# Expert tiles in batch order, with the last batch's routing and the combining of pairs placed among them

## The chip, the cores and the metric

One core of a Trainium2 chip runs the whole program. The metric is device time in microseconds (us) of one execution. The engines are TensorE (PE; its weight loads PEld), VectorE (DVE), ScalarE (ACT), GpSimd (POOL) and SyncE (SP), which here only issues transfers; each works through its own queue of instructions in order and waits for the others on semaphores.

## The reference

```python
x = x + gnn(adj, layernorm(x), W, b)          # 8 batches of 1024 tokens of 128 features
x = x + ffn(layernorm(x), gate_w, gate_b, w1, w2, w3)

def gnn(A, X, W, b):
    scores = where(A != 0, -arange(N), -inf)
    vals, idx = top_k(scores, 25)             # the first 25 neighbours of a token
    agg = max over those neighbours of X[idx] (and of 0 where degree <= 25)
    return relu(concat([X, agg]) @ W + b)

def ffn(x, ...):
    probs = softmax(x @ gate_w + gate_b)      # 16 experts
    top_probs, top_idx = top_k(probs, 2); top_probs /= sum(top_probs)
    # sum over the two experts e: top_probs[e] * ((silu(x @ w1[e]) * (x @ w2[e])) @ w3[e])
```

Everything is float32 at the interfaces; the layer norms have no parameters.

## The kernel before

A chunk is 512 tokens, half a batch; there are 16. For each chunk the graph part makes ranks of the neighbours, gathers the first 8 through GpSimd and takes the other 17 by 17 "slots": a one-hot matrix per slot (VectorE or ScalarE), 16 matmuls of 128x512 on TensorE into one of five banks (`slot_product`, line 1131), and a running maximum (`take_max`, line 827). What follows for a chunk (xs and near transposes, GNN product, x1, layer norm, pay rows, logits) is spread over the slots of the next chunk; after both halves of a batch the two best experts are picked (`route_first`), ranks are counted by matmuls (`route_product`), positions are found (`route_second`) and GpSimd scatters the batch's 2048 pay rows, each with its pair number, into `dispatched`, one region per expert (`scatter`). The chunks run as one unrolled chunk, a loop over 7 batches, and one unrolled chunk (`chunks`). For the last chunk the remaining steps stand behind its slots, one after the other, lines 1140 to 1180 on TensorE.

Then come 144 expert tiles of 128 rows. Which rows a tile has is in `tile_i`: 96 tiles (`KNOWN`) are laid out in the last chunk from the full blocks of the first seven batches (`known_counts`, `known_tiles`), 48 behind everything (`rest_tiles`), all sorted by expert. Per tile: SP reads a row number from `tile_i` and loads the rows (`load_rows`, lines 410 to 414); TensorE transposes them (1215), ScalarE evacuates (683), VectorE copies the expert's w1 and w2 to `w_tile` (1066, after a register load, 1060), TensorE makes both hidden products (1229), ScalarE the Silu (688), VectorE the product (1072), TensorE the output product (1238), ScalarE evacuates (693), and GpSimd turns the pair number into an integer (549) and scatters the result into `pair_rows` (558). TensorE's order in step j is: hidden product j+1, output product j-1, transpose j+3; VectorE's: product j+1, register load j+4, copy j+3. Two turns of 12 tiles (`UN`) are unrolled, the others loop, the last is unrolled. Regions are filled up to whole tiles by 16 transfers of zero rows (`fill_up`), two behind each dozen of row loads, eight times.

When all 144 scatters have landed, SP loads the pairs of four token tiles at a time (a quad, 512 KB, `load_pairs`), VectorE adds both experts' rows times their shares to x1 (1109, 1114), and ScalarE's queue stores the quad.

The order of everything is written out by hand. The waits around the change:

```python
sp.wait_ge(s_map, 1)                          # row loads: the first 96 tiles are laid out
sp.wait_ge(s_scat, 2 * (TILES - NB) * 16)     # seven batches are scattered
sp.wait_ge(s_slot, S * NCHUNK)                # one-hot buffers, which the rows reuse, are free
pe.wait_ge(s_map, 2)                          # tiles: the whole map
for u in range(UN):                           # pairs: all scatters landed
    sp.wait_ge(s_yst[u], 16 * TURNS)
```

Of the kernel before, what the change touches and what calls it, by code (L numbers as in the profile page):

```python
# [19 lines left out]
def build(nc, x, adj, W, bias, gate_w, gate_b, w1, w2, w3, out):  # L20
    f32, f16, i32, u32 = mybir.dt.float32, mybir.dt.float16, mybir.dt.int32, mybir.dt.uint32
    ALU = mybir.AluOpType
# [28 lines left out]
    ROUTE_AT, POSITIONS_AT = 13, 16  # L51
    EPS = 1e-5
# [7 lines left out]
    KNOWN = ((B - 1) * N * 2 - NE * (P - 1)) // P  # L60
    REST = PAIR_TILES - KNOWN
    MAPPED = 48
    UN = 12
# [3 lines left out]
    REGION = TOKENS + P  # L67
    PW = C + 1
    PAIRS = 2 * TOKENS
    FILL = NE * P  # L70

# [5 lines left out]
    dispatched = nc.dram_tensor("dispatched", (NE * REGION + FILL, PW), f32).ap()  # L77
# [3 lines left out]
    with ctx:  # L81
# [61 lines left out]
        taken = sb("taken", [P, NE], f32)  # L143
# [6 lines left out]
        cnt_i = sb("cnt_i", [P, 3, NE], i32)  # L150
        count = sb("count", [P, NE], f32)
        full = sb("full", [P, NE], f32)
        all_t = sb("all_t", [P, NE], f32)
        done_t = sb("done_t", [P, NE + 1], f32)
        left_t = sb("left_t", [P, NE], f32)
        upto = sb("upto", [P, NE], f32)
        step = sb("step", [P, NE], f32)
        one_e = sb("one_e", [P, NE], f32)
        first_row = sb("first_row", [P, 1], f32)
        cnt_fill = cnt_i[:, 2, :]  # L160
        nr = near[:, :, :, :].rearrange("p a b c -> p (a b c)")
        tile_no = sb("tile_no", [P, PAIR_TILES], f32)
        tile_row = sb("tile_row", [P, MAPPED * 2], f32)
        tile_f = sb("tile_f", [P, 2, MAPPED], f32)
        tile_i = sb("tile_i", [P, 2, PAIR_TILES], i32)
        w_tile = xs[:, :, :].rearrange("p t c -> p (t c)").rearrange("p (r h) -> p r h", r=2)
# [12 lines left out]
        xd_t = part_of(2, P).rearrange("p (r c) -> p r c", r=2)  # L179
        xd = part_of(UN, PW).rearrange("p (r c) -> p r c", r=UN)  # L180
        yd = part_of(UN, C).rearrange("p (r c) -> p r c", r=UN)
        pair_i = sb("pair_i", [P, UN], i32)

        QT = 4
        GB = 5
        pairs_in = shared[:, :, :].rearrange("p r f -> p (r f)").bitcast(f32)[:, 0:GB * QT * 2 * C].rearrange("p (g t c) -> p g t c", g=GB, t=QT)
# [98 lines left out]
        def expert_turns(eng, tiles):  # L285
# [3 lines left out]
            with eng.Fori(2, TURNS - 1) as i:  # L289
                tiles(UN * i, i, 2 * UN)  # L290
# [34 lines left out]
        def _(sp):  # L325
# [102 lines left out]
            for u in range(UN):  # L428
                load_rows(u, u)
# [851 lines left out]
```

## Time and profile before

| | |
|---|---|
| median of 3 runs | 1379.12 us (1378.08 to 1379.67) |
| the profiled execution | 1377.88 us, span 1376.1 us |
| granted TensorE clock, mean | 0.968 |
| PE busy | 1237.8 us (90%) |
| DVE busy | 1090.1 us (79%) |
| POOL busy | 1011.7 us (74%) |
| ACT busy | 962.3 us (70%) |
| PE idle 1074.5 to 1105.2 | 7.64 us busy of 30.70 |
| PE idle 1329.7 to 1376.1 | 0 us busy of 46.40 |

The shares are means over stages that differ: slots, the steps behind the last chunk, expert tiles, combining. The views by stage (busy time in a stretch) and the chain that ended last tell which engine counts where. Lines are those of the kernel before. Times in the trace count from the span's start; the clock is a share of full speed, 1 for 2.4 GHz and 0.5 for 1.2 GHz.

### The profile page before, as it was taken

What the parts mean: (1) busy time and instruction counts of PE and PEld (TensorE: products, weight loads), DVE (VectorE), ACT (ScalarE), POOL (GpSimd) and SP (SyncE); (2) the same over time, 40 slices, a digit from 0 to 9 for tenths busy, and PEclk for the clock granted to TensorE, in tenths of its full rate; (3) what the DMA queues carried; (4) which work ended last, traced back from release to release, by engine and by line L of the source; (5) the groups of instructions that cost most, each with busy time, mean ns of one, the idle gap of its engine ahead of it and who ended that gap; (6) DMA issues with size and microseconds to landing.
All of it is one profiled execution on the core that took longest, in us unless ns stands there. A gap on an engine that the chain in (4) does not pass through costs nothing.

```text
span 1376.1 us, 25536 instructions
## 1 busy us (share of the span) xinstructions
PE 1237.8 (90%) x6928; PEld 713.8 (52%) x6929; DVE 1090.1 (79%) x2069; ACT 962.3 (70%) x1028; POOL 1011.7 (74%) x949
## 2 busy tenths in 40 slices
PE   0899999999989998999899989998999489999960
PEld 0344454445545454445444444444554289999960
DVE  7879898979898988989798979898967555555549
ACT  1886978698778878796879597869877145555530
POOL 1678687887788788878787888788777088877860
PEclk9999999999999999999999999999999789999985
DMA  9634234334243334334342424343371123333339
GB/s 265 156 92 125 73 104 93 101 103 110 74 129 94 90 87 120 86 94 109 96 107 71 124 78 107 81 114 86 81 217 46 32 72 96 94 92 88 92 97 321
DMA packets 178978, 147.92 MB, mean 107 GB/s; under 512 B 85080, under 2 KB 157152, under 8 KB 178912
## 3 DMA queue, kind: packets, MB, share of 16 engines
q1 hardware_dynamic: 145376, 91.56, 24.8%
q0 software_dynamic: 25088, 51.50, 13.7%
q10 hardware_dynamic: 8448, 4.20, 1.0%
q14 instruction: 50, 0.41, 0.1%
q8 instruction: 16, 0.26, 0.1%
HBM read 97.80 MB, written 32.59 MB: 95 GB/s over the span
## 4 chain that ended last, share of the span: by engine, by line
PE 60%; DVE 15%; issue 11%; SPq 5%; ACT 3%; POOL 3%; DMA 2%; DVEq 1%; POOLq 0%; ACTq 0%
PE slot L1131 49%; PE slot L1229 4%; DVE onehot L817 3%; DVE agg L827 2%; SPq L410 2%; POOL pair_rows L558 1%; ACT xs L599 1%; SPq L414 1%; DVE onehot L1109 1%; DVE onehot L1114 1%; ACT pay L629 1%; PE fin_ps L1167 1%; PE fin_ps L1238 1%; SPq L367 1%; PE rk_ps L1238 1%
## 5 line engine op out<-in xcount | busy, mean ns | idle before, releaser
L1131 PE MATMUL slot<-onehot,xparts 128*128 128x512 f16 x4352 | 961.5, 381 | 38.2 <-DVE onehot L817 38.1
L505 POOL DMA_INDIRECT near<-feat,nb_row x512 | 662.9, 1295 | 216.4 <-issue 152.4
L1131 PEld LDWEIGHTS slot<-onehot,xparts 128*128 128x128 f16 x4352 | 427.6, 99 | 539.4 <-issue 49.1
L585 ACT ACTIVATE onehot<-onehot,one 128x2048 f16<-128x2048 f16 x192 | 372.7, 1989 | 0.0
L827 DVE TENSOR_TENSOR agg<-slot,agg 128x512 f32<-128x512 f32 x256 | 174.8, 683 | 99.2 <-PE slot L1131 96.2
L577 ACT ACTIVATE onehot<-rank_t,slot_bias 128x2048 f16<-128x2048 f16 x96 | 186.8, 1993 | 79.8 <-PE slot L1131 79.7
L577 ACT ACTIVATE onehot<-shared,slot_bias 128x2048 f16<-128x2048 f16 x96 | 186.6, 1992 | 66.2 <-PE slot L1131 56.3
L516 POOL DMA_INDIRECT dispatched<-pay,pos_i x128 | 163.5, 1278 | 69.6 <-issue 38.7
L558 POOL DMA_INDIRECT pair_rows<-onehot,pair_i x144 | 145.0, 1007 | 35.3 <-POOL pair_i L549 23.7
L1229 PE MATMUL slot<-onehot,xs 128*128 128x128 f32 x1152 | 156.7, 280 | 2.8 <-DVE xs L1066 2.7
L733 DVE TENSOR_TENSOR_SCAN shared<-shared 128x1024 f16<-128x1024 f16 x64 | 146.7, 2292 | 2.2
L1229 PEld LDWEIGHTS slot<-onehot,xs 128*128 128x128 f32 x1152 | 142.4, 195 | 5.3 <-ACT onehot L683 3.3
L817 DVE TENSOR_SCALAR onehot<-rank_t 128x4096 f16<-128x4096 f16 x88 | 110.1, 1252 | 14.7 <-PE slot L1131 14.7
L1072 DVE TENSOR_TENSOR onehot<-slot,onehot 128x256 f32<-128x256 f32 x144 | 61.1, 425 | 69.7 <-PE fin_ps L1238 34.9
L817 DVE TENSOR_SCALAR onehot<-shared 128x4096 f16<-128x4096 f16 x88 | 109.2, 1242 | 7.6 <-DMA shared<-shared 7.6
L688 ACT ACTIVATE onehot<-slot 128x256 f32<-128x256 f32 x144 | 55.1, 383 | 84.3 <-PE slot L1229 83.7
L1066 DVE COPY xs<-shared 128x512 f32 x144 | 63.4, 441 | 32.3 <-issue 28.0
L743 DVE FIND_INDEX8 found<-wanted,shared 128x8 uint32<-128x1024 f16 x64 | 77.9, 1219 | 0.0
L1215 PE MATMUL slot<-ident,onehot 128*128 128x128 f32 x144 | 40.0, 280 | 15.2 <-DVEq L979 9.4
L683 ACT ACTIVATE onehot<-slot 128x128 f32<-128x128 f32 x144 | 39.2, 273 | 19.8 <-PE slot L1215 19.8
L768 DVE TENSOR_TENSOR halves<-near 128x512 f32<-128x512 f32 x64 | 43.8, 684 | 4.3 <-DMA near<-feat,nb_row 4.2
L726 DVE TENSOR_SCALAR shared<-adj_in 128x1024 f16<-128x1024 int32 x64 | 44.3, 692 | 3.3 <-DMA adj_in<-in_adj 3.3
(142 smaller groups left out, 893.3 us busy)
## 6 DMA issues: line engine op xcount, KB each, us to landing
adj_in<-in_adj SPq DMA_DIRECT2D x64, 512.0 KB, 4.7
onehot<-dispatched SPq DMA_DIRECT2D x144, 64.5 KB, 1.9
near<-feat,nb_row POOLq DMA_INDIRECT x512
shared<-pair_rows SPq DMA_DIRECT2D x16, 512.0 KB, 5.9
xin<-in_x SPq DMA_DIRECT2D x8, 512.0 KB
feat<-fill SPq DMA_DIRECT2D x4, 1024.0 KB
feat<-xs SPq DMA_DIRECT2D x8, 512.0 KB, 6.1
shared<-in_L_ffn_w SPq DMA_DIRECT2D x2, 2048.0 KB
```

The costliest lines, as they stand in the source:

```text
L505: pool.indirect_dma_start(out=near[:, i, c, :], out_offset=None, in_=feat[:, :], in_offset=bass.IndirectOffsetOnAxis(ap=nb_row[:, h, i, c: ...
L516: pool.indirect_dma_start(out=dispatched[:, :], out_offset=bass.IndirectOffsetOnAxis(ap=pos_i[:, c, t:t + 1].bitcast(u32), axis=0), in_=pa ...
L558: pool.indirect_dma_start(out=pair_rows[:, :], out_offset=bass.IndirectOffsetOnAxis(ap=pair_i[:, u:u + 1].bitcast(u32), axis=0), in_=yd[:, ...
L577: act.activation(onehot[:, ring(h, s), part], rank_t[h][:, part], ACT.Abs, bias=slot_bias[:, s:s + 1]).then_inc(s_dist, 1)
L585: last = act.activation(part, part, ACT.Relu, bias=one[:, 0:1], scale=-1.0)
L733: dve.tensor_tensor_scan(running[:, i, :], member[:, i, :], member[:, i, :], 0.0, ALU.add, ALU.max)\
L743: last = dve.max_index(found[:, i, :], wanted[:, :], member[:, i, :])
L817: dve.tensor_scalar(onehot[:, ring(h, s), :], rank_t[h], float(SG + s + 1), None, ALU.is_equal)\
L827: dve.tensor_tensor(agg[:, h, :], bank[ring(h, s)][:, :], agg[:, h, :], ALU.max).then_inc(s_max, 1)
L1066: dve.tensor_copy(w_tile[:, u % 2, :], w12[:, ds(e, 1), :].rearrange("p a h -> p (a h)"))\
L1131: last = pe.matmul(bank[r][:, :], xparts[:, h, j, part_, :], onehot[:, r, j * CH:(j + 1) * CH], start=(j == 0 and part_ == 0), stop=(j == ...
L1229: last = pe.matmul(bank[2 + u % 2][:, c * P:(c + 1) * P], w_tile[:, u % 2, c * P:(c + 1) * P], xd_t[:, u % 2, :], start=True, stop=True)
```

## The change

- Tiles are ordered by batch: a tile map by stages (`early_map` in slots 1, 2, 5, 7 and 9 of the last chunk; `late_map` in tiles 17 to 19 for the last 32). Turns have 16 tiles; a batch's pairs lie in whole turns, so that the pairs of early batches are complete while later tiles run.
- The last batch is routed in two halves. Its first half is picked and ranked in slots 13 to 16 of the last chunk (`pick`, `picked`, `route_second` with a range of tiles), its second half among tiles 0 to 15 (constants `NEAR_AT` to `SEND_AT`); GpSimd scatters the second half in front of the pair rows of tile 15. The steps that stood behind the last chunk's slots stand there too, on TensorE, VectorE and ScalarE.
- Quads 0 to 11 are loaded, combined and stored between tiles 81 and 143 (`PAIRS_AT`), in two parts two tiles apart; quads 12 to 15 behind the tiles. Four buffers instead of five, in `near` instead of `shared`.
- The shares are worked out for seven batches in the last chunk, for the last behind the tiles.
- Pair numbers are integers from the start, and the scatter takes its indices from the loaded rows; the cast on GpSimd is gone. A row load of tile j waits for the scatter of tile j-16 (`s_yst`).
- All 144 tiles are written out on every engine, with constant waits. The 16 fills stand between the row loads of tiles 25 and 26. w3 is loaded after the first map, whose scratch lies in its buffer.

```diff
     LN1_AT, ROOT1_AT, SCALE1_AT, XS_AT, HI_AT, LO_AT = 8, 9, 10, 11, 12, 14
     ROUTE_AT, POSITIONS_AT = 13, 16
+    SHARE_AT, SHARED_AT = 11, 14
+    EARLY_MAP = (1, 2, 5, 7, 9)
...
+    UN = 16
     TURNS = PAIR_TILES // UN
-    assert PAIR_TILES % UN == 0 and KNOWN % UN == 0 and KNOWN % MAPPED == 0 and REST == MAPPED
+    HEAD = 3
+    SAFE = 2 * UN
+    LATE = (B - 1) * UN
+    STAGES = B - HEAD
+    SEGS = (STAGES + 1) * NE
...
+        QUADS = TILES // QT
+        FILL_AT = UN + 10
+        PAIRS_AT = [5 * UN + 1, 5 * UN + 5, 5 * UN + 9, 5 * UN + 13, 6 * UN + 1, 6 * UN + 5, 6 * UN + 9, 6 * UN + 13,
+                    7 * UN + 1, 7 * UN + 9, 8 * UN + 1, 8 * UN + 7] + [PAIR_TILES] * 4
+        for q_ in range(QUADS - 4):
+            assert PAIRS_AT[q_] >= UN * (max(q_ // 2, HEAD - 1) + 3)
+        NEAR_AT, MERGED_AT, PRODUCT_AT, X1_AT, STATS_AT, VAR_AT, RSTD_AT, APPLY_AT = 0, 0, 1, 2, 3, 4, 5, 6
+        TURN_AT, LOGITP_AT, LOGITD_AT, PICK_AT, RANKP_AT, RANKD_AT, SEND_AT, MAP_AT = 8, 9, 10, (11, 12), 14, 15, 15, 17
+        N_CONST = 17
...
+            sp.wait_ge(s_map, 1)
+            for k in range(2):
+                sp.dma_start(w3_sb[:, :, k, :], w3[:, k * P:(k + 1) * P, :].rearrange("e h o -> h e o"))\
+                    .then_inc(s_wexp, 16)
+
+
+            def load_rows(j):
+                u = j % UN
+                row = sp.value_load(tile_i[0:1, 1, j:j + 1], min_val=0, max_val=NE * REGION - P)
                 wait(sp, s_xdt, j - UN + 1)
...
-            for u in range(UN):
-                sp.wait_ge(s_yst[u], 16 * TURNS)
-            quads = TILES // QT
+                wait(sp, s_yst[u], 16 * (j // UN))
+                sp.dma_start(xd[:, row_slot(j), :], dispatched[ds(row, P), :]).then_inc(s_xd[u], 16)
+
+            def fill_up():
+
...
+            sp.wait_ge(s_scat, 2 * NB * HEAD * 16)
+            sp.wait_ge(s_slot, S * (NCHUNK - 1) + S - NRING + 1)
+            for j in EARLY_ROWS:
+                load_rows(j)
+            sp.wait_ge(s_slot, S * NCHUNK)
+            load_rows(UN - 1)
+            for j in range(UN, PAIR_TILES):
+                if j == FILL_AT:
+                    sp.wait_ge(s_filled_at, 1)
+                    sp.wait_ge(s_numbered, 1)
+                    fill_up()
+                if j == SAFE:
+                    sp.wait_ge(s_filled, NE * 16)
+                    sp.wait_ge(s_scat, 2 * TILES * 16)
+                    sp.wait_ge(s_fill, 16)
+                    sp.wait_ge(s_red, CT * NCHUNK)
+                if j == LATE:
+                    sp.wait_ge(s_map, 2)
+                load_rows(j)
+                for q in range(QUADS):
+                    if PAIRS_AT[q] == j:
+                        load_pairs(q)
+
...
+            for b in range(B - 2, B):
+                for u in range(UN):
+                    sp.wait_ge(s_yst[u], 16 * (b + 2))
+                for q in range(2 * b, 2 * b + 2):
+                    load_pairs(q)
...
+                      allow_small_or_imprecise_dtypes=True).then_inc(s_numbered, 1)
+            scatter(B - 1, range(CT), B, NCHUNK - 1)
+
+
+            for j in range(PAIR_TILES):
+                u = j % UN
+                if j == SEND_AT:
+                    scatter(B - 1, range(CT, NB), B + 1, NCHUNK)
...
-            expert_turns(pool, tiles)
+                pool.indirect_dma_start(
+                    out=pair_rows[:, :], out_offset=bass.IndirectOffsetOnAxis(ap=xd[:, row_slot(j), C:C + 1].bitcast(u32), axis=0),
+                    in_=yd[:, u, :], in_offset=None).then_inc(s_yst[u], 16)
...
+            evac_rows(0)
+            evac_rows(1)
+            evac_xs(NCHUNK - 1)
+            do_silu(0)
+            evac_rows(2)
+            for j in range(PAIR_TILES):
+                if j + 1 < PAIR_TILES:
+                    do_silu(j + 1)
+                if j:
+                    evac_y(j - 1)
+                if j + 3 < PAIR_TILES:
+                    evac_rows(j + 3)
+                if j == VAR_AT:
+                    root2(NCHUNK - 1)
+                if j == APPLY_AT:
+                    apply2(NCHUNK - 1, 1)
+                if j == TURN_AT:
+                    evac_x2(NCHUNK - 1)
+                for q in range(QUADS - 4):
+                    if j == min(PAIRS_AT[q] + 8, PAIR_TILES - 1):
+                        store_result(q)
+            shares(TILES - NB, TILES, B + 1)
+            evac_y(PAIR_TILES - 1)
+            for q in range(QUADS - 4, QUADS):
+                store_result(q)
             for g in range(GB):
...
+                    link(dve.tensor_tensor(head_w, head_w, over_t(jump[:, 0:NE], J), ALU.mult))
+                    link(dve.tensor_reduce(tile_block[:, 0:J], head_w, AX.X, ALU.add))
+                elif part == 2:
+                    link(dve.tensor_tensor(stage_w, by_stage(upto[:, NE:SEGS]).unsqueeze(2).broadcast_to([P, STAGES, W, NE]),
+                                           window_no[:, :, :].unsqueeze(3).broadcast_to([P, STAGES, W, NE]), ALU.is_le))
+                elif part == 3:
+                    link(dve.tensor_tensor(stage_w, stage_w, by_stage(jump[:, NE:SEGS]).unsqueeze(2).broadcast_to([P, STAGES, W, NE]), ALU.mult))
+                else:
+                    link(dve.tensor_reduce(moved[:, :, :], stage_w, AX.X, ALU.add))
+                    dve.tensor_tensor(tile_block[:, 0:J], tile_block[:, 0:J], tile_no[:, 0:J], ALU.add)
...
+            def late_map(part):
+
+                link = map_link
+                W = 2 * UN
+                ends = passed_2[:, 0:W * (NE + 1)].rearrange("p (j e) -> p j e", e=NE + 1)
+                if part == 0:
+                    dve.tensor_copy(cnt_fill[:, :], taken[:, B + 1, :]).then_inc(s_filled_at, 1)
+                    link(dve.tensor_scalar(late_blocks[:, 0, 0, :], taken[:, B + 1, :], float(P - 1), None, ALU.add))
...
+                                           tile_no[:, LATE:PAIR_TILES].unsqueeze(2).broadcast_to([P, W, NE + 1]), ALU.is_le))
+                    link(dve.tensor_tensor(ends, ends, jump_2[:, :].unsqueeze(1).broadcast_to([P, W, NE + 1]), ALU.mult))
+                else:
+                    link(dve.tensor_reduce(moved_2, ends, AX.X, ALU.add))
+                    link(dve.tensor_tensor(tile_block[:, LATE:PAIR_TILES], tile_block[:, LATE:PAIR_TILES], moved_2, ALU.add))
...
+            def first_weights():
                 dve.wait_ge(s_xt, NCHUNK - 1)
                 dve.wait_ge(s_parts, NCHUNK)
                 dve.wait_ge(s_feat, 16 * B)
...
-                link()
-                dve.sem_inc(s_map, 1)
+                dve.wait_ge(s_wexp, 64)
+                for j in range(4):
+                    load_expert(j)
...
+                    if not prep:
+                        if s in EARLY_MAP:
+                            early_map(EARLY_MAP.index(s))
+                        if s == ROUTE_AT:
+                            half = chain(s_rc, RC * b, RC_A)
+                            dve.wait_ge(s_lgd, 2 * b + 2)
+                            pick(half, range(CT), 0)
+                            pick(half, range(CT), 1)
+                            half()
+                            picked(b, range(CT))
+                        if s == SHARED_AT:
+                            shares(0, TILES - NB, 0)
+                        if s == S - 1:
+                            first_weights()
+                            route_second(b, b, range(CT), RC * b + RC_A, b + 1)
                     take_max(k, h, s)
 
...
+            last_half = chain(s_rc, RC * B, RC_A)
+            dve.wait_ge(s_share, 3)
+            hidden(0)
+            copy_weights(2)
+            for j in range(PAIR_TILES):
+                if j + 1 < PAIR_TILES:
+                    hidden(j + 1)
+                if j + 4 < PAIR_TILES:
+                    load_expert(j + 4)
+                if j + 3 < PAIR_TILES:
+                    copy_weights(j + 3)
+                if j == MERGED_AT:
+                    agg_merge(NCHUNK - 1, 1)
+                if j == X1_AT:
+                    gnn_out(NCHUNK - 1, B - 1, 1)
+                if j == STATS_AT:
+                    ln2_stats(NCHUNK - 1)
+                if j == RSTD_AT:
+                    ln2_scale(NCHUNK - 1, B - 1, 1)
+                if j == LOGITD_AT:
+                    logits_out(NCHUNK - 1, 1)
+                if j == PICK_AT[0]:
+                    dve.wait_ge(s_lgd, NCHUNK + 1)
+                    pick(last_half, range(CT, NB), 0)
+                if j == PICK_AT[1]:
+                    pick(last_half, range(CT, NB), 1)
+                    last_half()
+                    picked(B - 1, range(CT, NB))
+                if j == RANKD_AT:
+                    route_second(B - 1, B, range(CT, NB), RC * B + RC_A, B + 1)
+                if j in (MAP_AT, MAP_AT + 1, MAP_AT + 2):
+                    late_map(j - MAP_AT)
+                for q in range(QUADS - 4):
+                    if j == PAIRS_AT[q]:
+                        combine(q, 0)
+                    if j == PAIRS_AT[q] + 2:
+                        combine(q, 1)
+            for q in range(QUADS - 4, QUADS):
+                if q == QUADS - 2:
+                    shares(TILES - NB, TILES, 1)
+                    dve.wait_ge(s_share, 6)
+                combine(q, 0)
+                combine(q, 1)
 
...
+            pe.wait_ge(s_map, 1)
+            load_expert(0)
...
+            transpose_rows(0)
+            transpose_rows(1)
+            pe.wait_ge(s_routed, B + 1)
+            transpose_xs(NCHUNK - 1, B - 1, 1)
+            hidden_product(0)
+            transpose_rows(2)
+            for j in range(PAIR_TILES):
+                if j + 1 < PAIR_TILES:
+                    hidden_product(j + 1)
+                    if j + 1 == LATE:
+                        pe.wait_ge(s_map, 2)
+                    load_expert(j + 1)
+                if j:
+                    output_product(j - 1)
+                if j + 3 < PAIR_TILES:
+                    transpose_rows(j + 3)
+                if j == NEAR_AT:
+                    transpose_near(NCHUNK - 1)
+                if j == PRODUCT_AT:
+                    gnn_product(NCHUNK - 1, 1)
+                if j == TURN_AT:
+                    transpose_x2(NCHUNK - 1, 1)
+                if j == LOGITP_AT:
+                    logit_product(NCHUNK - 1)
+                if j == RANKP_AT:
+                    route_product(B, range(CT, NB))
+            output_product(PAIR_TILES - 1)
```

In the piece for the tile loop of VectorE, `combine` holds the same operations as before, `c` choosing the expert.

## Rows read from the trace of the kernel before

**Rows 1.** Stages: length, busy PE PEld DVE ACT POOL (instructions), clock, DMA share, GB/s
```profile
1009.00:1074.50 65.50, 64.84 (x320) 31.73 (x318) 43.09 (x86) 41.56 (x27) 45.29 (x40) 1.00 0.28 85
1074.50:1105.20 30.70, 7.64 (x54) 6.01 (x53) 16.51 (x55) 5.51 (x11) 6.57 (x7) 0.66 0.16 42
1105.20:1329.70 224.50, 216.93 (x1870) 213.33 (x1870) 124.44 (x290) 120.67 (x430) 186.74 (x293) 0.99 0.31 88
1329.70:1376.10 46.40, 0.00 (x0) 0.00 (x0) 33.88 (x129) 0.28 (x1) 3.98 (x6) 0.54 0.85 278
```

**Rows 2.** Chain that ended last, between last chunk and tiles: start us, us, what
```profile
1074.45 0.45 PE fin_ps L1140 x4
...
1082.95 2.08 ACT pay L629 x4
...
1089.06 0.30 DVE best L893
...
1102.77 0.56 DVEq L1060
...
1105.22 2.04 PE slot L1229 x8
```

**Rows 3.** The same chain, hidden products of two tiles one after the other
```profile
1117.86 0.89 PE slot L1229 x8
...
1119.31 0.89 PE slot L1229 x8
```

**Rows 4.** The same chain, in the last chunk: GNN and logit products
```profile
1029.11 0.22 PE fin_ps L1153 x2
...
1066.74 0.80 PE fin_ps L1167 x8
```

**Rows 5.** Groups of the tile stage (1106 to 1328): busy us, mean ns | idle before
```profile
L558 POOL DMA_INDIRECT pair_rows<-onehot,pair_i x139 | 140.1, 1008 | 34.4 <-POOL pair_i L549 23.1 <-ACT onehot L693 8.9 <-issue 2.5
L1066 DVE COPY xs<-shared 128x512 f32 x142 | 62.6, 441 | 30.3 <-issue 25.9 <-PE slot L1229 0.5
L1072 DVE TENSOR_TENSOR onehot<-slot,onehot 128x256 f32<-128x256 f32 x143 | 60.7, 425 | 68.8 <-PE fin_ps L1238 33.9 <-PE rk_ps L1238 24.3 <-ACT onehot L688 8.9
L688 ACT ACTIVATE onehot<-slot 128x256 f32<-128x256 f32 x144 | 55.1, 383 | 84.3 <-PE slot L1229 83.7 <-issue 0.6
...
L549 POOL CAST pair_i<-onehot 128x1 int32<-128x1 f32 x141 | 35.0, 249 | 0.3
```

**Rows 6.** Line 1215 (transposes of rows): idle until, us, times
```profile
  DMA onehot<-dispatched: 12.5, 10
```

**Rows 7.** SP's queue in order of time: start us, us, what it issues
```profile
1075.55 12.51 SPq L414 DMA_DIRECT2D onehot<-dispatched  x12
1096.98 1.86 SPq L422 DMA_DIRECT2D dispatched<-fill  x2
1118.65 15.28 SPq L414 DMA_DIRECT2D onehot<-dispatched  x12
```

**Rows 8.** Line 414 (row loads): from issue to landing
```profile
DMA to landing us min/median/max: 1.8/1.9/2.7
```

**Rows 9.** GpSimd's queue, one scatter of many alike: start us, us, [idle before]
```profile
1099.40 0.96 POOL L516 DMA_INDIRECT dispatched<-pay,pos_i  x1 [0.30 <-issue]
```

**Rows 10.** VectorE: map operation in the last chunk, and line 836 (ns min/median/max)
```profile
L932 DVE TENSOR_REDUCE tile_f<-xs 128x48 f32<-128x768 f32 x2 | 1.9, 953 | 0.1
...
L836 DVE SCALAR_TENSOR_TENSOR x<-gnn_tmp,xin x16: 691/692/693, 125.9 to 1079.9; 128x512 f32 x14, 128x512 f32<-128x512 f32 x2
```

**Rows 11.** Line 678 (Exp of the shares): its table load
```profile
L678 ACT ACT_TABLE_LOAD  x1: 1283/1283/1283, 1086.8 to 1086.8; - x1
```

**Rows 12.** Chain that ended last, the tail: start us, us, what
```profile
1333.36 2.25 DMA pair_rows<-onehot,pair_i
1335.69 3.88 DMA shared<-pair_rows
...
1340.80 1.05 DVE onehot L1114 x4
```

More of the change, by code:

```diff
@@ L164, in build, with pieces @@
-        tile_f = sb("tile_f", [P, 2, MAPPED], f32)
+        window_no = sb("window_no", [P, STAGES, 2 * UN], f32)
+        tile_block = sb("tile_block", [P, PAIR_TILES], f32)
         tile_i = sb("tile_i", [P, 2, PAIR_TILES], i32)
+        early = adj_in[:, :, :].rearrange("p t n -> p (t n)").bitcast(f32)
+        late = xin[:, :, :].rearrange("p t c -> p (t c)")
+        def pieces(v, *sizes):
+            ends = [sum(sizes[:i + 1]) for i in range(len(sizes))]
+            assert ends[-1] <= v.shape[1]
+            return [v[:, e - n:e] for e, n in zip(ends, sizes)]
@@ L450, in load_pairs @@
+            def fill_up():
+                for e in range(NE):
+                    row = sp.value_load(cnt_fill[0:1, e:e + 1], min_val=0, max_val=NE * REGION - P)
+                    sp.dma_start(dispatched[ds(row, P), :], fill[:, e, :]).then_inc(s_filled, 16)
             def load_pairs(q):
@@ L508, in gather, with scatter @@
                         .then_inc(s_near[i], 16)
-            def scatter(b):
-                pool.wait_ge(s_pos, b + 1)
-                pool.wait_ge(s_pay, 2 * (b + 1))
+            def scatter(b, tiles, positions, payloads):
+                pool.wait_ge(s_pos, positions)
+                pool.wait_ge(s_pay, payloads)
                 pool.nop(nofuse=True)
-                for t in range(NB):
+                for t in tiles:
                     for c in range(2):
@@ L635, in evac_x2, with shares @@
                 act.activation(x2_t[:, :], fin_ps[:, :], ACT.Copy).then_inc(s_x2tev, 1)
+            def shares(first, last, batches):
+                act.wait_ge(s_gaps, batches)
+                act.activation(gap_exp[:, first:last], gap[:, first:last], ACT.Exp).then_inc(s_exp, 1)
             def slots(k, b, h, prep, fin):
@@ L901, in route_first @@
[L901 to L911 removed]
+                pick(link, range(NB), 0)
@@ new lines, in route_first, with route_second @@
+                pick(link, range(NB), 1)
+                link()
+                picked(b, range(NB))
+            def route_second(b, n_th, tiles, base_, products):
+                link = chain(s_rc, base_, RC_B)
+                n = len(tiles)
+                r = slice(tiles[0], tiles[-1] + 1)
+                before = taken[:, ds(n_th, 1), :]
+                after = taken[:, ds(n_th + 1, 1), :]
+                dve.wait_ge(s_route, products)
+                link(dve.tensor_tensor(pos_e[:, r, :], fin_ps[:, 0:n * NE].rearrange("p (t e) -> p t e", e=NE),
+                                       before.broadcast_to([P, n, NE]), ALU.add))
+                link(dve.tensor_tensor(after, fin_ps[:, n * NE:(n + 1) * NE].unsqueeze(1), before, ALU.add))
```

495 lines of the change are left out of this document (198 added, 297 removed).

## The prediction

> **What bounds the kernel now.** I read the busy time by stage first, then the chain that ended last. The last chunk is bound by TensorE: 64.8 us busy in 65.5, with VectorE at 43.1 [rows 1]. The next 30.7 us hold 7.6 us of TensorE work [rows 1]: the chain there goes through the last chunk's transposes, pay, picking the experts and the tile map, one step after the other, until the first hidden product at 1105.2 [rows 2]. The expert tiles take 224.5 us [rows 1], and the last 46.4 us [rows 1] have no TensorE at all: scatter, load of the pairs, 16 quads combined on VectorE [rows 12]. So about 77 us lie outside the two stages in which TensorE works.
>
> Inside the tile stage one tile is 1.45 us from hidden product to hidden product [rows 3], all of it TensorE (eight matmuls of 0.11, four more, a transpose); 144 x 1.45 = 208.8. The other 15.7 us of 224.5 are a cold start (its first eight matmuls take 2.04 us [rows 2], 0.89 later [rows 3]) and rows that came late (12.5 us of idle time by DMA, in 10 places [rows 6]). Why late: SP needs 15.28 us for 12 rows in the loop [rows 7], 1.3 each, and two fills behind each dozen. VectorE idles 68.8 us ahead of its 143 products, 0.48 per tile; ScalarE 84.3, 0.59 per tile [rows 5].
>
> **The change, part by part.** The sum is made against the profiled execution: 1377.88 us, 1.8 above its span; the median of three, 1379.12, is 1.2 higher.
>
> *The gap ahead of the tiles.* After the last slot product TensorE waits only for rows, weights and `s_routed`, then transposes xs (0.45 [rows 2]) and starts the first hidden product. VectorE must have done `first_weights` and half of `route_second` in slot 16: four register loads (0.3 to 0.56 each [rows 2]) and two copies (0.44 each [rows 5]) plus the first ranks, about 4.5 us behind slot 15, so 0.5 to 1 us behind the last product. `s_wexp` is waited for there, with the last `take_max` queued behind it; w3 now waits for the map (slot 9, some 20 us before), so it should be in. First hidden product at 1075.5 instead of 1105.2: **-29.7**.
>
> Does VectorE still keep the last chunk covered? New there: map operations of 2560 elements; 768 take 0.953 [rows 10], scaled 2.8 each, three of them, three of 0.96, and some 20 small ones at up to 0.30 [rows 2], 0.22 taken, together 16 us where 11 stood; half of the picking, 3.2 (0.30 is for 128 elements [rows 2], here 64, 12 links at 0.26); shares, weights and ranks, 5. VectorE goes from 43 to about 56 of 65.5. Walking through the slots, it lags most at slot 9, where a one-hot, a near reduction (1.45) and the map's last part (5.0) stand in front of the maximum: 5.6 us, 1.6 slots; five banks and one-hots made three slots ahead allow more, and slots 10 and 11, with little in them, win it back. I take 0, bounds -0.7 (a pay wait that goes) to +5.
>
> *The tile stage: work that moves in.* TensorE: near transposes 0.44, GNN 1.78 (16 matmuls, 0.22 for two [rows 4]), x2 0.44, logits 0.80 [rows 4], ranks 0.5: **+4.0**, which nothing hides, since TensorE is the bound. VectorE gets 13.8 us in tiles 0 to 19 (merge 0.7, GNN 1.4, statistics 1.6, scale and logits 0.5, picks 3.3, ranks 1.5, three map steps of 1.6), of which 20 x 0.48 = 9.6 fit if evenly spread. They are not: a product's copy of weights ends some 0.55 us before TensorE wants it, so a lump above 1.0 is felt. ScalarE gets a Sqrt between Silus, a table load each way (1.28 [rows 11]), with the next Silu queued behind the wait for the statistics, and four pay operations, 2.08 [rows 2]. TensorE's own waits stand in order too: behind `s_agg`, `s_pay` and `s_x2tev` waits the next tile's hidden product. Bounds 4 (13.8 less 9.6) and 16 (all of the 13.8 and both table loads, less the 0.55). Walked tile by tile: 0.4 at tile 5 (statistics ahead of the copy), 1.1 at tile 6, 0.5 at tile 7 (Sqrt and Silu tables), 0.8 at tile 9 (pay), some 0.7 at the merge; then 1.8 for the two picks, 0.4 for the ranks, 2.8 for the three map steps: 3.5 until tile 10 and 5 until tile 20, **+8.5**. Start (first Silu table, evacuations) **+3**.
>
> *The fill, which I think is missed.* Before, fills went two by two between dozens of rows. Now all 16 stand between row 25 and row 26 on SP, behind `s_filled_at`, which VectorE sets in tile 17, 2.5 us into it. Two fills with constant indices took 1.86 us from issue to issue's end [rows 7], 1.12 to 1.5 apart; 16 take about 17.9, row 26 another 1.1 to issue and 1.9 to land [rows 8]: 23.4 us after the start of tile 17. TensorE wants row 26 at the end of tile 23, 7 x 1.45 + 2.8 (map steps) = 12.9 us after it. It stands **10.5 us**, bounds 6 (tiles slower on the way) and 16 (1.5 per fill). After such a pause the clock is low (0.66 over the gap before [rows 1]); two tiles' products at 2.04 instead of 0.89 cost **+2.5**.
>
> *Rows and scatters afterwards.* SP took 12.51 us for 12 rows with constant indices [rows 7], 1.1 each as against 1.3; under 1.45, so the late rows of [rows 6] go. New is that row j waits for the scatter of tile j-16. GpSimd loses the cast (0.249 per tile [rows 5]) and scatters every 0.96 + 0.30 = 1.26 us [rows 9]. It is behind by 8 x 1.26 = 10 us twice (halves of the last batch, the second in front of tile 15's pair rows), 7 tiles; a scatter lands 2.25 us later [rows 12]. Ring round: 1.1 + 1.9 + 4.6 tiles + 0.3 + 2.3 = 12.3 us of 16 x 1.45 = 23.2; 10 us more just fit. Taken as 0.
>
> *Combining between tiles.* 12 quads x 2 parts x 1.05 [rows 12] = 25.2 us over tiles 81 to 137, where 57 x 0.48 = 27.4 are free; each lump is right at the limit of 1.0. **+2**, bounds 0 and 10. Loads of pairs stand in SP's queue between rows, result stores on ScalarE's.
>
> Unrolling, integer numbers, GB 4, one more constant: 0; the first 24 tiles stand unrolled in before and run at 1.45 [rows 3]. Small things **+3** (clock dips, code).
>
> Stage: 208.8 + 4.0 + 8.5 + 3 + 10.5 + 2.5 + 2 + 3 = 242.3 against 224.5: **+17.8**.
>
> *The tail.* After the last output product: Exp of the last shares stands in front of the last evacuation (table 1.28), evacuation 0.3, scatter to landing 2.25, pairs 3.88, quads 14 and 15 at 1.05 a part = 4.2 [rows 12], store some 2.7 (end of the combining to the end of the span in [rows 1, 12]), gaps 0.6: 15.2 instead of 46.4, **-31.2**. Quads 12 and 13 are combined meanwhile.
>
> Sum: -29.7 + 17.8 - 31.2 = -43.1; 1377.9 - 43.1 = 1334.8. **I forecast 1335 us.**
>
> A rule that speaks against this: GpSimd's and VectorE's shared port. An addition with two SBUF inputs took 691 to 693 ns in all 16 cases [rows 10], though GpSimd issued transfers beside most of them and was busy for only 6.6 of the 30.7 us around the last one [rows 1]. The Trainium skill (GPSIMD Engine Reference, Key points) says that GpSimd shares its SBUF interfaces with VectorE and contends with instructions of two SBUF inputs; by it the combining, now beside scatters, would be slower. The trace shows nothing of that, which is why this is a small rival.
>
> **The rivals.**
> - *The port* (the combining takes twice as long, for whatever reason): 25.2 more against 27.4 free, so 21 more: 1356. Against: [rows 10].
> - *Row loads queue behind pair loads.* A pair load of 512 KB takes 3.88 us [rows 12]; a row behind it waits. Hidden if rows are 3 tiles ahead. After the fill the lead is zero and grows by 1.45 less 1.2 (SP's 1.1 and two more waits) per tile, to some 9 tiles by tile 81, so I expect it hidden; with half of it felt, 12 x 1.9 = 23: 1358. The Trainium skill (DMA: Bandwidth & Descriptors, Queues, rings and completion order) says that a queue's descriptors are consumed in ring order on each DMA engine; no row of before has a row load behind a pair load.
> - *The fill is hidden*, because the tiles up to 23 are slow by themselves: 13 less, 1322.
> - *Slower: scatters set the pace.* If a scatter costs GpSimd more than 1.45 us, row loads (waiting for scatter j-16) and the tiles follow it. Break-even needs 43 us over 144 tiles, 1.75 us per scatter; at 1.8: 144 x 0.35 = 50, 1385. For: its mean alone, 1.008 [rows 5], is above the 0.96 of the quiet ones. Against: with 0.3 it is still 1.3.
>
> **How the numbers follow.** Forecast 0.60; fill hidden 0.15; port 0.06; pair loads 0.11; scatters 0.04; the rest (weights or map late in the last chunk) 0.04, between these. The range from 1317 (fill hidden, waits at their lower bounds) to 1352 (waits at 16, fill at 16) holds the first two and part of the others, 0.8. Faster by over 0.2%, about what a measurement of this kernel can tell: 0.95; within: 0.01; slower: 0.04.
>
> **What would show it.** Right: no gap between the last slot product and the first transposes above 2 us; TensorE idle some 10 us about tile 23, ended by the row DMA, with 16 fills on SP before it; 1.45 per tile from 30 to 80; 15 us from the last output product to the end. Wrong: row waits after tile 40, VectorE's products late between tiles 81 and 137, GpSimd never idle. What breaks the forecast most is a stall that comes with each tile, since it counts 144 times.

## The result, and the profile after

The changed kernel takes 1344.33 us (median of 4 runs, 1340.19 to 1345.65) against 1379.39 for the kernel before: a ratio of 0.975, 95% interval 0.973 to 0.977, or 35 us. The forecast was 1335, a gain of 43.1. Profile to profile it is 1377.88 us before and 1345.65 after, 32.2 less; the profiled execution of the changed kernel is the slowest of its four.

The stages after, with the columns of [rows 1]:

```profile
1020.40:1085.90 65.50, 64.59 (x326) 31.70 (x324) 52.15 (x110) 42.98 (x29) 46.53 (x40) 1.00 0.41 116
1085.90:1086.40 0.50, 0.50 (x7) 0.44 (x5) 0.43 (x3) 0.37 (x2) 0.00 (x0) 1.00 0.40 106
1086.40:1326.00 239.60, 221.44 (x1912) 215.54 (x1910) 157.17 (x440) 125.70 (x441) 156.42 (x158) 0.98 0.45 129
1326.00:1343.90 17.90, 0.00 (x0) 0.00 (x0) 8.05 (x32) 1.14 (x3) 4.82 (x3) 0.58 0.50 146
```

Against [rows 1]: the gap ahead of the tiles 30.7 to 0.5 (-30.2), the tile stage 224.5 to 239.6 (+15.1), the tail 46.4 to 17.9 (-28.5). That would be -43.6. But the last slot product ends at 1085.9 instead of 1074.5: 11.4 us were lost before any of these stages, and -43.6 + 11.4 = -32.2.

The chain of work that ended last, in the place of [rows 2]:

```profile
1079.84 6.04 PE slot L1237 x28
1085.88 0.22 PE slot L1320 x2
1086.10 0.45 PE fin_ps L1246 x4
...
1087.19 1.28 ACT L703
...
1089.83 0.35 PE slot L1336
```

From slot products to row transposes without a pause; then the first Silu's table load.

The tile stage in five stretches (same columns): up to the fills, the fills, behind them, without and with combining:

```profile
1086.40:1134.50 48.10, 42.08 (x358) 39.49 (x356) 32.18 (x102) 26.33 (x82) 31.99 (x33) 1.00 0.27 75
1134.50:1144.80 10.30, 0.03 (x1) 0.00 (x0) 0.85 (x2) 0.28 (x2) 6.77 (x7) 0.66 0.37 109
1144.80:1150.00 5.20, 5.18 (x33) 5.18 (x34) 1.27 (x3) 1.98 (x7) 0.97 (x1) 0.69 0.28 63
1150.00:1204.00 54.00, 53.94 (x484) 53.70 (x483) 31.83 (x75) 30.66 (x111) 35.78 (x37) 1.00 0.36 99
1204.00:1326.00 122.00, 120.20 (x1043) 117.16 (x1041) 91.04 (x259) 66.45 (x240) 80.91 (x82) 1.00 0.58 167
```

The stall, in order of time on TensorE (idle time and releaser at the end of a row):

```profile
1133.92 0.61 PE L1345 MATMUL rk_ps<-adj_in,onehot 128*128 x4
1144.82 0.48 PE L1320 MATMUL slot<-ident,onehot 128*128 128x128 f32 x1 [10.28 <-DMA onehot<-dispatched]
1145.09 1.91 PE L1336 MATMUL slot<-onehot,xs 128*128 128x128 f32 x8
```

and on SyncE's queue, merged:

```profile
1115.44 0.34 SPq L439 DMA_DIRECT2D onehot<-dispatched  x1
1124.57 17.42 SPq L445 DMA_DIRECT2D dispatched<-fill  x16
1142.79 2.66 SPq L439 DMA_DIRECT2D onehot<-dispatched  x3
```

Row 25, nothing for 9 us (8.0 of them a wait for the counts that VectorE sets in tile 17), 16 fills, row 26. The first products behind the stall take 1.91 us at half clock; the mean over their stretch is 0.69.

The tail on the same chain, in the place of [rows 12]:

```profile
1326.77 0.21 ACT gap_exp L656
1326.98 0.17 ACT onehot L708
1327.16 0.03 POOLq L577
1327.19 2.96 POOL pair_rows L578
1330.15 0.31 POOLq L88
1330.46 2.25 DMA pair_rows<-onehot
...
1332.85 3.86 DMA near<-pair_rows
...
1336.79 1.14 DVE onehot L1172 x4
```

The scatter of the last tile but one holds up the last one for 2.96 us; [rows 9] had 0.96 for a scatter.

**Where the 11.4 us went.** In six of the loop's seven turns TensorE waits some 3.5 to 3.9 us, in the odd chunk, for the normalized rows (`pay`) before their transposes (0.8 us in the first turn). The waits of TensorE (us in total, times, longest) from 200 to 1000 us, before:

```profile
PE fin_ps L1161 <- ACT pay L629: 21.6, 6, 3.8
```

and after:

```profile
PE fin_ps L1267 <- ACT pay L646: 23.3, 6, 3.9
```

Behind this wait the granted clock is low. Three of six stretches of 30 us from the start of the wait on (columns of [rows 1]; the clock stands ahead of the last two numbers), before:

```profile
274.00:304.00 30.00, 26.42 (x124) 12.65 (x124) 22.35 (x35) 28.47 (x24) 23.90 (x21) 0.94 0.38 95
...
536.00:566.00 30.00, 26.53 (x133) 13.05 (x132) 24.15 (x37) 28.46 (x25) 23.91 (x21) 1.00 0.41 108
665.00:695.00 30.00, 26.54 (x119) 12.64 (x118) 21.20 (x34) 28.47 (x25) 24.21 (x20) 0.89 0.35 88
```

and after:

```profile
275.00:305.00 30.00, 26.11 (x117) 12.59 (x117) 21.22 (x35) 28.54 (x25) 24.21 (x20) 0.89 0.34 88
...
541.00:571.00 30.00, 26.26 (x116) 12.64 (x117) 20.96 (x34) 28.27 (x24) 24.21 (x20) 0.89 0.34 87
673.00:703.00 30.00, 26.11 (x124) 12.73 (x122) 22.51 (x35) 29.38 (x26) 24.15 (x20) 0.94 0.35 94
```

All six are 0.94, 0.94, 1.00, 0.89, 0.94, 1.00 before and 0.89, 0.89, 0.89, 0.94, 0.94, 0.89 after. A mean of 0.94 is 3.4 us at half clock (1.2 GHz), 0.89 is 6.8. The loop has 17.0 us of it before and 34.0 after. TensorE worked through 14.8 and 29.6 us of it and still waited in the rest, so the time lost is an estimated 7.4 us (half of the difference of the working time) to 8.5 us (half of the whole difference).

### The profile page after: what moved, and what is told of

Its sections match the earlier page's. It is cut to its first block, busy times and chain, and to the rows that moved or that the text cites. A ratio compares the mean times of both kernels' runs of the same rounds, so it can differ in the third digit from the quotient of the medians.

```text
span 1343.9 us, 24311 instructions
## 1 busy us (share of the span) xinstructions
PE 1243.0 (92%) x6928; PEld 712.1 (53%) x6928; DVE 1090.5 (81%) x2094; ACT 964.9 (72%) x1032; POOL 979.3 (73%) x806
## 4 chain that ended last, share of the span: by engine, by line
PE 62%; DVE 14%; issue 11%; ACT 4%; POOL 3%; DMA 3%; SPq 2%; DVEq 1%; ACTq 0%; POOLq 0%
PE slot L1237 44%; PE slot L1336 9%; PE rk_ps L1345 4%; DVE onehot L840 4%; DVE agg L850 2%; POOL dispatched L541 2%; ACT xs L616 2%; POOL near L530 1%; PE slot L1320 1%; ACT pay L646 1%; SPq L392 1%; PE fin_ps L1273 1%; DMA xin<-in_x 1%; PE fin_ps L1267 1%; DVE stats L810 1%
## 5 line engine op out<-in xcount | busy, mean ns | idle before, releaser
L541 POOL DMA_INDIRECT dispatched<-pay,pos_i x128 | 172.5, 1348 | 49.1 <-issue 37.8
L578 POOL DMA_INDIRECT pair_rows<-onehot x144 | 144.9, 1006 | 76.7 <-issue 60.3
L1345 PE MATMUL rk_ps<-adj_in,onehot 128*128 x576 | 88.8, 277 | 0.3 <-DVE onehot L1159 0.2
L1345 PEld LDWEIGHTS rk_ps<-adj_in,onehot 128*128 128x128 f32 x576 | 76.2, 193 | 0.9 <-issue 0.6
```

The lines of the kernel that those rows point to most:

```text
L541: pool.indirect_dma_start(out=dispatched[:, :], out_offset=bass.IndirectOffsetOnAxis(ap=pos_i[:, c, t:t + 1].bitcast(u32), axis=0), in_=pa ...
L578: pool.indirect_dma_start(out=pair_rows[:, :], out_offset=bass.IndirectOffsetOnAxis(ap=xd[:, row_slot(j), C:C + 1].bitcast(u32), axis=0), ...
L1345: last = pe.matmul(y_ps[j % 2][:, 0:P], hid_t[:, j % 2, c * P:(c + 1) * P], w3_sb[:, ds(e, 1), c, :].rearrange("p a o -> p (a o)"), start= ...
```

## The experiments

The kernel before was timed again beside each group of runs (medians 1378.07, 1380.02 and 1375.91 us). The ratios are against these; times of different groups compare to some 3 us only.

**Undo the burst's place: fills ahead of row 32.**

```diff
-FILL_AT = UN + 10
+FILL_AT = SAFE            # 32
```

> The changed kernel with its 16 filling stores issued ahead of the row load of tile 32 instead of tile 26. Theory (the stall of 10.28 us at 1134.5 is SyncE's queue: the loads of tiles 26 to 31 stand behind the wait for the filling rows, 8.0 us, and behind the 16 stores, 18.2 us): those six loads now go out ahead of the wait, TensorE has six more tiles of 1.45 us, 8.7 us, to do, and the gap shrinks from 10.3 to 1 to 3 us; the half-speed stretch behind it (10.2 us at half clock, tiles of 2.8 us) goes or shrinks. Together 8 to 13 us less: 1331 to 1336. Rival (the stall is the landing of the rows, or the scatters of the last half batch on GpSimd that the loads of tile 32 wait for): the gap stays near 10 us, moved to tile 32, and the time stays at 1342 to 1346.

Measured: 1348.8 us, ratio 0.978 (0.976 to 0.981): nothing won. The stall moved to tile 32, as the rival said, and grew to 14.7 us, which the rival did not. SyncE's queue tells why:

```profile
SPq L298 <- DMA pair_rows<-onehot: 14.8, 4, 11.9
```

The load of row 31 waits 11.9 us for the scatter of tile 15, which stands behind the half batch's 8 scatters on GpSimd, and the fills now stood behind that load.

**One load earlier: fills ahead of row 31.**

```diff
-FILL_AT = UN + 10
+FILL_AT = SAFE - 1        # 31
```

> The changed kernel with the 16 filling stores one row load earlier than in a_fill32: ahead of the load of tile 31, not of tile 32. In a_fill32 the load of tile 31 waited until 1134.39 for the scatter of tile 15, which GpSimd issues behind its 8 scatters of the last half batch, and the filling stores waited behind that load. Theory (the place in SyncE's queue alone makes the stall): the stores run from about 1123 to 1142 as in the changed kernel, while TensorE has five more tiles (5 x 1.45 = 7.3 us) than there; its gap falls from 10.3 to about 3 us, the half clock behind it from 10.2 us to 0 to 4; 8 to 11 us less, 1333 to 1337. Rival (the half batch's scatters on GpSimd, not SyncE, end the stall): the gap stays at 10 to 15 us and the time at 1342 to 1350.

Measured: 1334.42 us, ratio 0.967 (0.965 to 0.969), 9.9 us under the changed kernel. TensorE's waits in the tile stage:

```profile
PE slot L1336 <- DVE xs L1065: 6.6, 9, 1.2
PE slot L1320 <- DMA onehot<-dispatched: 2.8, 1, 2.8
```

The stall is 2.8 us and no half clock follows it. So the stall is one of place in SyncE's queue, between two limits: behind the five more loads (tiles 26 to 30) that can go out, ahead of the one that waits for GpSimd.

**Transposes of the loop one slot later**, in both kernels.

```diff
-    ... PAY_AT, X2_AT, ... = ..., (9, 12), (10, 13), ...
+    ... PAY_AT, X2_AT, ... = ..., (9, 12), (10, 14), ...
```

> The changed kernel with the transposes of the normalized rows, and their eviction, one slot later in the odd chunks (slot 14 instead of 13). In each of the six loop turns TensorE stands 3.89 us ahead of these transposes, and runs at half clock for 3.4 or 6.8 us behind that. Theory (the rows come late by VectorE and ScalarE, and the wait with its low clock is what the loop lost): the six gaps fall under 0.5 us and the 34 us of half clock in the loop go: 25 to 40 us less, 1304 to 1320. Rival (VectorE paces the odd chunk itself, and TensorE would wait for its one-hots or maxima instead): the gap moves to another slot, and the time falls by less than 10 us.

> The kernel before with the same one-slot shift of the transposes in the odd chunks. Its six gaps are 3.46 to 3.81 us (21.6 in all) and its half clock behind them 17.1 us in all. Theory: both go, 18 to 30 us less, 1349 to 1361; and the changed kernel with the same shift is then faster than this one by 43 to 47 us, not by the 35 measured, since the 11 us that the loop lost were in this gap and the clock behind it. Rival (the loop of the changed kernel is slower by something else): the distance between the two shifted kernels stays at 35 us.

Measured: 1362.97 us (0.989, 0.987 to 0.991) and 1401.21 us (1.017, 1.015 to 1.019): some 19 and 23 us slower than without the shift. Both expectations missed. TensorE's waits, changed kernel with the shift:

```profile
PE fin_ps L1273 <- ACT xs_t L652: 29.3, 6, 4.9
PE fin_ps L1267 <- ACT pay L646: 2.6, 6, 0.4
```

The wait moved to the product behind the eviction of these transposes. One slot later the eviction stands behind two one-hot passes of 1.99 us more on ScalarE, and each wait grew from 3.9 to 4.9 us. The first turn, which had 0.8, now waits 2.5. The half clock in the loop grew with it, to 51.0 us in the changed kernel and 47.6 in the one before. The lateness is thus in ScalarE's queue, and the order there was tried next.

**ScalarE's order in the odd chunk**, in both kernels.

```diff
-    ... PAY_AT, X2_AT, ... = ..., (9, 12), (10, 13), ...   # pay behind the next batch's eight passes
+    ... PAY_AT, X2_AT, ... = ..., (9, 11), (10, 13), ...   # ahead of them
```

> The changed kernel with ScalarE's four normalizing passes of the odd chunk (0.49 us apart, 2.0 us) ahead of its eight of the next batch (3.1 us), in place of behind them. Theory (TensorE's 3.89 us wait ahead of the transposes and its half clock are what the loop lost): the six gaps fall to 0.5 to 1 us, the 34 us of half clock in the loop fall to below 10; 15 to 35 us less, 1309 to 1330. Rival (ScalarE is the bound of the odd chunk: it has no gap from 266.1 to 288.0): the wait moves on to the eviction ahead of the logits product or to ScalarE's last one-hot of the chunk, and less than 10 us are won.

> The kernel before with the same exchange on ScalarE. Theory: its six gaps of 3.46 to 3.81 us and 17.0 us of half clock go too, 15 to 28 us less, 1351 to 1364, and the change is then worth 42 to 47 us (this kernel less a_payfirst), not the 35 of the two kernels as they are: what the change's loop lost was lost in this wait. Rival (the changed kernel's loop is slower by something else): the distance stays at 35.

ScalarE in the first turn, changed kernel:

```profile
270.07 3.88 ACT L602 ACTIVATE onehot<-onehot,one 128x2048 f16<-128x2048 f16 x2
273.86 3.17 ACT L616 ACTIVATE xs<-xin,std 128x128 f32<-128x128 f32 x8
276.94 2.06 ACT L646 ACTIVATE pay<-x,std 128x256 f32 x4
```

and with the exchange:

```profile
268.21 3.88 ACT L602 ACTIVATE onehot<-onehot,one 128x2048 f16<-128x2048 f16 x2
271.99 2.06 ACT L646 ACTIVATE pay<-x,std 128x256 f32 x4
273.96 3.17 ACT L616 ACTIVATE xs<-xin,std 128x128 f32<-128x128 f32 x8
```

Measured: 1320.78 us (0.957, 0.956 to 0.959) and 1356.60 us (0.983, 0.981 to 0.985), 23.6 and some 23 us less. TensorE's waits in the changed kernel:

```profile
PE fin_ps L1273 <- ACT xs_t L652: 5.2, 6, 0.9
PE fin_ps L1267 <- ACT pay L646: 4.5, 6, 0.8
```

The six waits fall to 4.5 us in all (a new one at the logits product is 5.2), in both kernels alike, and there is no half clock in either loop. The loops now end together: the last chunk's first maximum is taken at 996.2 and 996.1 us. So the changed loop is slower by nothing but this wait and its clock. The distance of the two kernels is 35.8 us, however (37.7 profile to profile), not 42 to 47: the number that the rival named, though not for its reason. Behind the loop the changed kernel lost again: its last chunk takes 63.0 us instead of 60.5 (VectorE waits there 4.7 us, was 2.1, for GpSimd's scatters of the batch before, since GpSimd did not get faster with the loop), its tile stage 240.9 instead of 239.6; and the kernel before won 1.7 in its tile stage (222.8).

**One part of the change alone: the table of counts**, in the kernel before.

```diff
-        taken = sb("taken", [P, NE], f32)
+        taken = sb("taken", [P, B + 2, NE], f32)
...
+                before = taken[:, ds(b, 1), :]
+                after = taken[:, ds(b + 1, 1), :]
...
-                                       over_t(taken[:, :]), ALU.add))
-                link(dve.tensor_tensor(taken[:, :], fin_ps[:, NB * NE:NB * NE + NE], taken[:, :], ALU.add))
+                                       before.broadcast_to([P, NB, NE]), ALU.add))
+                link(dve.tensor_tensor(after, fin_ps[:, NB * NE:NB * NE + NE].unsqueeze(1), before, ALU.add))
```

> The kernel before with one part of the change alone: the counts of each batch kept in a table that is read and written at the batch's place (two address computations on VectorE's queue in each loop turn), instead of in one place. Theory A (the two register operations, 0.10 us in a turn, and the code they add ahead of the jump are what delays VectorE): VectorE's wait at the loop's jump goes from 2.7 to 3.0 up to 3.0 to 3.3 us, the gap ahead of the transposes from 3.6 to 3.9, and the time rises by 6 to 13 us, to 1385 to 1392. Theory B (the place of the loop in VectorE's program, or the traffic at the jump, does it): the jump stays at 2.7 to 3.0 us and the time within 3 us of 1379.

Measured: 1381.83 us, ratio 1.0029 (1.0016 to 1.0043), some 4 us slower. The time would fit theory B too, which allowed 3 us about 1379; the waits decide for theory A, at less than its price:

```profile
PE fin_ps L1163 <- ACT pay L629: 23.1, 6, 3.9
```

With the table VectorE's second addition of counts starts 0.13 us behind the end of the first in every turn, in either kernel; without it 0.03. At the loop's jump, between the last maximum of a turn and the first one-hot of the next, VectorE idles 2.6 to 2.8 us (before 2.3 to 2.6, changed kernel 2.6 to 3.0). What the traces give together:

| kernel | six waits, us | half clock in the loop, us | last chunk's first maximum, us |
|---|---|---|---|
| before | 21.6 | 17.0 | 1014.5 |
| before, with the table | 23.1 | 20.4 | 1018.8 |
| changed, all pairs at the end (below) | 23.3 | 17.0 | 1017.1 |
| changed, fills at 31 | 23.3 | 30.6 | 1023.4 |
| changed, fills at 32 | 23.3 | 34.0 | 1024.3 |
| changed | 23.3 | 34.0 | 1025.4 |

Less half of the half clock, the last column is 1006.0 for the kernel before and 1007.3 to 1008.6 for the five others. So the table costs an estimated 1.3 to 2.6 us by itself, and the rest is the clock, which came out between 17.0 and 34.0 us behind waits of the same length: two runs with the same loop and equal waits are 8.3 us apart (1017.1 and 1025.4). What decides between them is open. So is why the jump takes longer: with ScalarE's exchange it takes 2.3 to 2.7 us in both kernels, so the table alone does not do it.

**Undo the combining between tiles.**

```diff
-PAIRS_AT = [5 * UN + 1, ...] + [PAIR_TILES] * 4
+PAIRS_AT = [PAIR_TILES] * QUADS
```

The loops over the quads on ScalarE, VectorE and SyncE follow it.

> The changed kernel with all 16 groups of pairs combined behind the last tile, none between the tiles. Theory (between the tiles the combining costs little, behind them it has nothing beside it): the tile stage gets shorter by 2 to 6 us (the tiles from 81 on, 1.52 us on average against 1.45), and the tail longer by 12 groups of 2.1 us (the last two took 4.3 us), 22 to 27 us, less what loads ahead save: 16 to 25 us more, 1360 to 1369. Rival (VectorE and GpSimd share a port, so combining beside the scatters costs about what it costs at the end): within 5 us of 1344.

Measured: 1356.50 us, ratio 0.983 (0.982 to 0.985), 12 us more than the changed kernel, below the expected 16 to 25. Tiles 80 to 143 take 91.8 us instead of 96.1: the combining costs them 4.3. The tail is 39.6 us instead of 17.9; the loop happened to be 8.3 us shorter (table above). GpSimd's last scatters here:

```profile
1314.62 1.13 POOL L575 DMA_INDIRECT pair_rows<-onehot  x1 [0.30 <-issue]
1316.05 21.48 POOL L575 DMA_INDIRECT pair_rows<-onehot  x1 [0.30 <-issue]
1337.84 1.79 POOL L575 DMA_INDIRECT pair_rows<-onehot  x1 [0.31 <-issue]
```

One scatter takes 21.48 us, while VectorE adds pairs from 1313.5 on without a gap, an addition every 0.26 us. In the changed kernel the same place:

```profile
1325.68 1.06 POOL L578 DMA_INDIRECT pair_rows<-onehot  x1 [0.31 <-ACT onehot L708]
1327.04 3.11 POOL L578 DMA_INDIRECT pair_rows<-onehot  x1 [0.30 <-issue]
1330.46 0.97 POOL L578 DMA_INDIRECT pair_rows<-onehot  x1 [0.31 <-issue]
```

and VectorE beside it:

```profile
1327.13 1.13 DVE L1172 SCALAR_TENSOR_TENSOR onehot<-near,weight,x 128x128 f32<-128x128 f32 x4
1328.18 1.13 DVE L1176 SCALAR_TENSOR_TENSOR onehot<-near,weight,onehot 128x128 f32<-128x128 f32 x4
```

**Keep VectorE still until that scatter has landed**, on top of the exchange.

```diff
+dve.wait_ge(s_yst[UN - 2], 16 * TURNS)
 for q in range(QUADS - 4, QUADS):
     ...
```

> a_payfirst with one wait more: VectorE starts the last four groups of pairs only when the scatter of the last tile but one has landed. In the changed kernel, in a_fill31 and in a_payfirst that scatter took 3.11 us where the others take 0.97, and the last one starts behind it; VectorE combined two groups without a gap beside it (1301.7 to 1303.8 in a_payfirst). In a_pairs_end, with 12 groups more there, it took 21.48 us. Theory (VectorE's unbroken combining holds up GpSimd's making of the descriptors, a port that they share): the scatter takes 0.97 to 1.1 us, the last one starts 2.1 us sooner, the two groups are combined while the last pairs load, and the end comes 1.5 to 2.2 us sooner, 1318.5 to 1319.4. Rival (the scatter is slow for another reason, such as GpSimd's program running out or the results' stores): it still takes 3.1 us, and the time is the same or up to 2 us more, since the two groups come later.

Measured: the scatter takes 0.96 us.

```profile
1301.42 0.96 POOL L578 DMA_INDIRECT pair_rows<-onehot  x1 [0.30 <-issue]
1302.69 0.97 POOL L578 DMA_INDIRECT pair_rows<-onehot  x1 [0.30 <-issue]
```

So it was VectorE's additions that held it up. By what way is not shown by this run. The time says little: 1320.32 us (0.959, 0.957 to 0.961) against 1320.78 (0.957, 0.956 to 0.959), nothing that the runs can tell apart; profile to profile the span is 1.3 us shorter. The last scatter starts 2.3 us sooner, but the load of the last pairs now takes 4.82 us instead of 3.85, for a reason that was not tried.

**All three edits, and a fourth.**

> The three edits together in the changed kernel: ScalarE's exchange of a_payfirst, the filling stores ahead of the load of tile 31 as in a_fill31, the wait of a_pf_tail. Theory (three separate costs): in a_payfirst the gap behind the filling stores is 11.0 us and the half clock behind it 13.7 us; they fall to 3 us and 0 to 4: 8 + 5 us off a_pf_tail, 1305 to 1310. Rival (with the loop shorter the stall is set by the scatters of the half batch): less than 5 us off a_pf_tail.

> a_three with ScalarE's exponential of the last batch's shares, and its table load of 1.28 us, moved from ahead of the last tile's eviction to the place where ScalarE waits for the row of tile 31 (idle 2.83 us in a_fill31, from 1140.2). Theory: the load of this table and of the next one, 2 x 1.28 us, lie in that idle time, and the last eviction, the last scatter and the end come 1.3 to 1.8 us sooner: 1304 to 1308.5, under a_three by 1 to 2 us. Rival (ScalarE's 2.8 us come out of the tiles behind the gap, or the last scatter is held up by the one ahead of it): within 0.7 us of a_three.

```diff
 # a_four: ScalarE, at j == FILL_AT - 3 of the tile loop
+shares(TILES - NB, TILES, B + 1)
```

Measured: 1310.70 us, ratio 0.952 (0.950 to 0.954), and 1311.20 us, 0.952 (0.950 to 0.955). The three add up, 9.6 us off the exchange with that wait alone, a little less than expected; the stall is 3.2 us. Moving the exponential won nothing, as its rival said: the last eviction comes 0.7 us behind the start of its product instead of 1.6, but GpSimd's scatters, 1.27 us from one to the next without a pause, then set the last one's start. Two constants and one wait take the changed kernel from 0.975 to 0.952 of the kernel before, some 32 us.

## Why the forecast held, and where it failed

**The gap ahead of the tiles** (-29.7): -30.2. The last chunk kept its length (60.5 us from first maximum to last product, 60.0 before), as "I take 0" said.

**Unrolling and integer numbers at 0, and nothing said of the loop.** This is the step that failed. The loop was taken as it was; it came out 10.9 us longer, 11.4 with the last chunk. The table of counts had been read in the diff as a place for the map's numbers, not as two computed addresses more on VectorE's queue in a loop where TensorE waits for ScalarE, and ScalarE for VectorE. A few tenths per turn lengthened six waits by 1.7 us in all, by an estimated 2.4 with the slots around them; the clock behind the waits made it 11.

**The tile stage** (+17.8): +15.1. The fill stall, 10.5 forecast, was 10.28 at the row named; the low clock behind it, 2.5 forecast, cost 1.6 (one tile of 2.8 us, the next 1.6, and a slow transpose). Up to the stall 25 hidden products took 48.1 us, 11.9 over 25 x 1.45, where 4.0 + 8.5 + 3 were forecast: 5.8 over in TensorE's busy time (42.1), and 6.0 of waits instead of 11.5. From 1150 to 1204 a tile is 1.45 us; no row is late there, and none of the scatters' rival is seen. The combining cost 4.3 (forecast 2, and 3 of small things).

**The tail** (-31.2): -28.5. All its terms are there but one: between last eviction and last scatter lie 3.3 us, for which only gaps had been counted; 2.1 are the blocked scatter, the rest the scatter ahead of it in the queue.

**Luck.** The tail gained 2.7 us less than forecast and the tile stage lost 2.7 less, which cancel, so the whole miss, 10.9 us from profile to profile, is the loop's and the last chunk's 11.4 less the gap's 0.5. That 1344 still lies in the stated range is chance as far as the loop goes: the bounds were made for waits and fill, and no term stood for the loop. The two terms named for the upper bound, 7.5 and 5.5 above the forecast, give 1348 and not 1352.

**The port** was a rival for VectorE's additions, at 1356. These kept their pace, one every 0.26 us; it was GpSimd that stood still. The Trainium skill (SBUF — State Buffer, SBUF: two separate sides) says that VectorE and GpSimd share one pair of ports as an exclusive lock, held for a whole instruction: by a VectorE operation in a two-port mode, or by one with two SBUF inputs against a GpSimd operation that reads SBUF. Of the two-port kind it says that a transfer issued from GpSimd appears blocked, since its descriptors can't be written. The additions here have two SBUF inputs. The trace agrees with it in that the transfer waits, 3.11 and 21.48 us beside unbroken additions and 0.96 without them. But the rule has the lock end with each instruction, here every 0.26 us, and the trace shows waits of many. Nor was every scatter held: those next to the held ones, at 1325.68 in the changed kernel and at 1314.62 and 1337.84 with all pairs at the end, took 1.06, 1.13 and 1.79 us beside the same additions. So the port is argued here, not shown. Between tiles VectorE pauses after each part, and no scatter beside the additions took more than 1.13 us there. That the 21.48 us ended 5 us before the additions did is not explained by a run here.

## What to carry to other kernels

Count what a change adds to a loop's queues even where it looks like bookkeeping, and find who waits, through two engines, for the one that gets it: there a tenth per turn is multiplied. A burst of issues on one queue belongs between the last transfer that is ready and the first that waits for something. A short piece of VectorE work in the shadow of the end need not be free when GpSimd still has a transfer to issue; here it held one for 2.1 us.

## What the runs showed of the hardware

Waits of 3.88 to 3.89 us on TensorE, in the same loop, were followed by half clock for 17.0 us in one run (all pairs at the end) and 34.0 in another (the changed kernel), over six turns, and the loops ended 8.3 us apart. Six waits of 4.9 us and one of 2.5 went with 47.6 and 51.0 us of half clock, and the loops with waits of at most 0.9 us had none. Behind one wait of 3.9 us TensorE worked at half clock for up to 6.2 us, which cost an estimated 3 us more than the wait's own length.
